# Q and K chunk loads moved from ScalarE's queue to SyncE's, ahead of the even output stores, and a third exponential buffer

## The chip, the cores and the metric

One Trainium2 chip, all 8 of its cores. Every core runs the same program on its own 1024 of the 8192 tokens; nothing is exchanged between cores. The metric is device time in microseconds (us) of the slowest core.

## The reference

```python
xn = _layernorm(x, axis=-1)                       # x: (2, 4096, 4096) float32
# attention inside each token, over the head dimension (D = 128, 32 heads, 8 kv heads)
q = jnp.einsum('bse,edh->bsdh', x, Wq) + bq
k = jnp.einsum('bse,edh->bsdh', x, Wk) + bk
v = jnp.einsum('bse,edh->bsdh', x, Wv) + bv
k = jnp.repeat(k, SCALE, axis=-1)                 # SCALE = 4
v = jnp.repeat(v, SCALE, axis=-1)
scores = jnp.einsum('bsdh,bseh->bsde', q, k) / np.float32(np.sqrt(D))
attn = jax.nn.softmax(scores, axis=-1)
out = jnp.einsum('bsde,bseh->bsdh', attn, v)
# ffn: y = x @ weight.T + bias, plus a rank-16 LoRA term chosen by the token's batch index
x = x + attn(xn) + ffn(xn)
```

For each token the scores are a 128 x 128 matrix over the head dimension, whose sum runs over the 8 kv heads once the four q heads of a group are added up.

## The kernel before

The kernel is written engine by engine, with semaphores set by hand. It has five stages.

Stage 1 normalises the 8 token tiles (128 tokens each) and transposes them into xnT. Stage 2 (L427) multiplies xnT with 48 weight blocks for q, k and v; stage 3 transposes q and k (L536) and writes them to a scratch tensor in DRAM, qkscr (L561). Stage 4 (L611) computes the ffn into ffno. The change touches none of them.

Stage 5 is the attention of the tokens and the assembly of the output. It is cut into 8 tiles of 128 tokens (NT = 8, index tt), each into 4 chunks of 32 tokens; `cki` counts the chunks from 0 to 31. The engines work as follows.

- Chunk loads. `qk_load(eng, cki)` (L702 to L708) issues two DMAs, one for q into qst (L704) and one for k into kst (L706), 64 KB each, with two buffers of each. Before the change ScalarE issues them: chunks 0 and 1 ahead of its work, and chunk `cki + 2` after the 8 exponentials of chunk `cki`.
- TensorE, for each chunk: 32 score matmuls in 8 groups of four (L775), into three PSUM buffers s_ps; then 64 matmuls (L792, L795) that multiply the exponentials with v, in two halves ("subs") of 16 tokens, into two PSUM buffers a_ps and b_ps. Before a sub it waits until VectorE has multiplied out the sub two before it (`vmark_mult[vs - 2]`). The text calls the score part S(cki) and the rest O(cki). TensorE's order is S(0), O(0), S(1), O(1) and so on.
- ScalarE: 8 exponentials per chunk (L820), from s_ps into ebf. ebf has two buffers, so chunk `cki` waits for O(`cki - 2`) (`ten_osub(cki - 2, 1)`).
- VectorE, in order: for each sub a reciprocal (L834) and a multiply into tmpa_full (L839); after each second sub, one quarter of the tile (32 tokens, index qq) is added to the input and to the ffn in xasm (L852, L858). The first of these adds in a tile waits until the whole input tile is in xasm (semaphore XS).
- xasm has three buffers of 128 x 4096 float32, one for each tile in turn (`tt % 3`; the first of them is called xasm_e). It holds the input tile on the way in and the finished output on the way out.
- SyncE stores quarters 0 and 2 of each tile (`emit_out`, L718), 512 KB each, as soon as VectorE has finished each (semaphore OD). That is all it does in stage 5.
- GpSimd stores quarters 1 and 3 (`emit_out1`, L734, semaphore OG) and loads the input tiles (L750), in two DMAs of 1024 KB. Its order is: for tile tt from 3 on, wait until all four stores of tile tt - 3 have landed (OD and OG), load tile tt, then issue the two stores of tile tt - 2.

All DMAs of x and of the output move runs of 32 float32, 128 bytes.

Of the kernel before, what the change touches and what calls it, by code (L numbers as in the profile page):

```python
# [16 lines left out]
P = 128  # L17
TPC = 1024
NT = TPC // P
# [14 lines left out]
def build(taps=DEBUG_TAPS, phases=5):  # L34
# [26 lines left out]
    with ExitStack() as ctx:  # L61
# [34 lines left out]
        BO = [S(ctx, nc, "BO0"), S(ctx, nc, "BO1")]  # L96
# [5 lines left out]
        SQ = S(ctx, nc, "SQ")  # L102
        TEN = S(ctx, nc, "TEN")
# [14 lines left out]
        @block.gpsimd  # L118
        def _(g):
            g.dma_start(out=id_sb[:], in_=id_d).then_inc(GQ.h, 16)  # L120
            g.dma_start(out=bq_sb[:], in_=bq_d).then_inc(GQ.h, 16)
            g.dma_start(out=bk_sb[:], in_=bk_d).then_inc(GQ.h, 16)
            g.dma_start(out=bv_sb[:], in_=bv_d).then_inc(GQ.h, 16)
            g.dma_start(out=fb_sb[:], in_=fb_d).then_inc(GQ.h, 16)
            g.dma_start(out=lsi_sb[:], in_=lsi_d).then_inc(GQ.h, 16)
            g.dma_start(out=bsel_sb[:], in_=bsel_d).then_inc(GQ.h, 16)
            GQ.n += 7 * 16
            for ft in range(2):
                g.dma_start(out=wsl[ft][:].rearrange("p (c f) -> p c f", f=P),
                            in_=wall[ft].rearrange("(c p) f -> p c f", p=P))\  # L130
                    .then_inc(WQ[ft].h, 16)
                WQ[ft].n += 16
# [445 lines left out]
        with nc.psum_tensor("f_ps0", [P, 512], F32) as f_ps0, \  # L578
# [53 lines left out]
            tap_xnT_sq = SQ.n  # L632
# [25 lines left out]
        ten_schunk = lambda ck: p5_ten0 + ck * 10 + 8  # L658
        ten_osub = lambda ck, sidx: p5_ten0 + ck * 10 + 8 + sidx + 1
# [16 lines left out]
        def qk_mark(cki):  # L676
            return 32 * (cki // 2 + 1)
# [7 lines left out]
        with ExitStack() as p5ctx:  # L685
            def p5sb(n_, s_):
                return p5ctx.enter_context(nc.sbuf_tensor(n_, s_, BF16, side="right"))
            qst = [p5sb(f"qst{i}", [NJ, 32 * P]) for i in range(2)]
            kst = [p5sb(f"kst{i}", [NJ, 32 * P]) for i in range(2)]
            ebf = [p5sb(f"ebf{i}", [P, 32 * P]) for i in range(2)]  # L690
            xasm = [xasm_e] + [
                p5ctx.enter_context(nc.sbuf_tensor(f"xasm{i}", [P, P * 32], F32, side="right"))
                for i in range(1, 3)]
# [8 lines left out]
            def qk_load(eng, cki):  # L702
                t0 = (cki // 4) * P + (cki % 4) * 32
                eng.dma_start(out=qst[cki % 2][:].rearrange("j (t d) -> j t d", t=32),  # L704
                              in_=scr5[0:8, t0:t0 + 32, :]).then_inc(QK[cki % 2].h, 16)
                eng.dma_start(out=kst[cki % 2][:].rearrange("j (t d) -> j t d", t=32),  # L706
                              in_=scr5[8:16, t0:t0 + 32, :]).then_inc(QK[cki % 2].h, 16)
                QK[cki % 2].n += 32  # L708

            @block.sync  # L710
            def _(sy):
                sy.wait_ge(SCA.h, p4_sca_end)
                if taps:
                    sy.wait_ge(SQ.h, tap_xnT_sq)

                def emit_out(tt, qq):
                    sy.wait_ge(VEC.h, vmark_q[(tt, qq)])
                    sy.dma_start(  # L718
                        out=out_d[tt * P + qq * 32: tt * P + (qq + 1) * 32, :]
                        .rearrange("t (d h) -> d t h", h=32),  # L720
                        in_=xasm[tt % 3][:, qq * 1024:(qq + 1) * 1024]
                        .rearrange("d (t h) -> d t h", h=32)).then_inc(OD[tt % 3].h, 16)
                    OD[tt % 3].n += 16

                for tt in range(NT):
                    emit_out(tt, 0)
                    emit_out(tt, 2)

# [32 lines left out]
            @block.tensor  # L761
            def _(t):
                t.wait_ge(SCA.h, p4_sca_end)
                for tt in range(NT):
                    for ck in range(4):
                        cki = tt * 4 + ck
                        t.wait_ge(QK[cki % 2].h, qk_mark(cki))
                        for g in range(8):
                            gidx = cki * 8 + g
                            if gidx >= 3:  # L770
                                pc, pg = divmod(gidx - 3, 8)
                                t.wait_ge(SCA.h, sca_exp(pc, pg))
                            for k4 in range(4):
                                ts = g * 4 + k4
                                mm = t.matmul(  # L775
                                    s_ps[gidx % 3][:, k4 * P:(k4 + 1) * P],
                                    kst[cki % 2][:, ts * P:(ts + 1) * P],
                                    qst[cki % 2][:, ts * P:(ts + 1) * P],
                                    start=True, stop=True)
                            mm.then_inc(TEN.h, 1)  # L780
                            TEN.n += 1
                        for ts in range(32):
                            sidx = ts // 16
                            vs = cki * 2 + sidx
                            if ts % 4 == 0:
                                t.wait_ge(SCA.h, sca_exp(cki, ts // 4))
                            if ts % 16 == 0 and vs >= 2:
                                t.wait_ge(VEC.h, vmark_mult[vs - 2])
                            tok = tt * P + ck * 32 + ts
                            vrep = vall[:, tok * 9:tok * 9 + 8].unsqueeze(2)\  # L790
                                .broadcast_to([P, 8, 4])
                            t.matmul(a_ps[vs % 2][:, (ts % 16) * 32:(ts % 16) * 32 + 32],  # L792
                                     ebf[cki % 2][:, ts * P:(ts + 1) * P], vrep,
                                     start=True, stop=True)
                            mmb = t.matmul(b_ps[vs % 2][:, ts % 16:ts % 16 + 1],  # L795
                                           ebf[cki % 2][:, ts * P:(ts + 1) * P],
                                           vall[:, tok * 9 + 8:tok * 9 + 9],
                                           start=True, stop=True)
                            if ts % 16 == 15:
                                mmb.then_inc(TEN.h, 1)  # L800
                                TEN.n += 1
            p5_ten_end = TEN.n

            @block.scalar
            def _(s):
                s.wait_ge(BO[0].h, 8 * 16)
                s.wait_ge(BO[1].h, 8 * 16)
                if taps:
                    s.wait_ge(SQ.h, tap_xnT_sq)
                qk_load(s, 0)  # L810
                qk_load(s, 1)
                for tt in range(NT):
                    for ck in range(4):
                        cki = tt * 4 + ck
                        for g in range(8):
                            gidx = cki * 8 + g
                            s.wait_ge(TEN.h, ten_sgrp(cki, g))
                            if g == 0 and cki >= 2:
                                s.wait_ge(TEN.h, ten_osub(cki - 2, 1))
                            s.activation(ebf[cki % 2][:, g * 512:(g + 1) * 512],  # L820
                                         s_ps[gidx % 3][:], AF.Exp).then_inc(SCA.h, 1)
                            SCA.n += 1
                        if cki + 2 < 4 * NT:
                            qk_load(s, cki + 2)
            p5_sca_end = SCA.n

            @block.vector
# [103 lines left out]
```

## Time and profile before

| | us |
|---|---|
| median of 3 runs | 1570.15 |
| lowest, highest of the 3 | 1566.07, 1659.24 |
| the profiled execution | 1567.01 |
| its span, core 3 (the slowest) | 1565.3 |
| spans of the 8 cores | 1557.6 to 1565.3 |

The span runs from a core's first instruction to its last. The profiled execution took 1.7 us more than the span of its slowest core, and 3.1 us less than the median. Engine names in the profile: PE is TensorE, PEld its weight loads, DVE VectorE, ACT ScalarE, POOL GpSimd, SP SyncE; ACTq and SPq are the sequencers of those engines, which issue DMAs. "L775" is line 775 of the kernel. Stage 5 runs from about 1277 us to the end.

### The profile page before, as it was taken

To read this page: it belongs to the slowest core of one execution; us is meant where nothing else is said; L and a number is where in the kernel's file an instruction comes from. 1 tells how busy PE (TensorE), PEld (TensorE's weight loads), DVE (VectorE), ACT (ScalarE), POOL (GpSimd) and SP (SyncE) were. 2 spreads that over 40 slices of the span, in tenths; PEclk is the share of its full clock that TensorE was granted. 3 is DMA by queue.
4 is the path that set the end of the run, shared out by engine and by line. 5 is a ranking of instruction groups with operands and counts; after the bars stand their busy time and mean duration, and the time that the engine had idled before them with its cause. 6 is when DMAs were issued, how large, how long until landed. Compare 5 with 4: busy or idle time off the path is not lost.

```text
span 1565.3 us, 20243 instructions; the slowest of 8 cores (1557.6 to 1565.3 us)
## 1 busy us (share of the span) xinstructions
PE 1380.6 (88%) x8705; PEld 693.4 (44%) x8705; DVE 217.0 (14%) x268; ACT 485.1 (31%) x504; POOL 212.5 (14%) x127
## 2 busy tenths in 40 slices
PE   2469999999999999999969999999999987678752
PEld 1234444444444444444434444444444446566641
DVE  5742000000000000000000000000000005545443
ACT  5830111011011123333343233233233345456541
POOL 1001111110111110111001011011101112122222
PEclk9999999999999999999959999999999985555555
DMA  9809877778877778877655876786787689889888
GB/s 253 232 1 101 81 77 71 71 78 81 81 78 70 71 78 81 81 77 71 67 108 54 81 78 61 77 81 65 70 81 73 64 107 129 129 124 137 123 126 127
DMA packets 440870, 144.77 MB, mean 92 GB/s; under 512 B 433408, under 2 KB 433440, under 8 KB 439584
## 3 DMA queue, kind: packets, MB, share of 16 engines
q0 software_dynamic: 340160, 109.92, 65.4%
q1 hardware_dynamic: 83584, 28.31, 8.4%
q10 hardware_dynamic: 17040, 5.24, 3.0%
q8 instruction: 71, 1.16, 0.3%
q14 instruction: 15, 0.12, 0.0%
HBM read 207.20 MB, written 20.97 MB: 146 GB/s over the span
## 4 chain that ended last, share of the span: by engine, by line
PE 75%; issue 10%; DMA 7%; ACT 4%; POOL 2%; DVE 1%; POOLq 0%; ACTq 0%; DVEq 0%; SPq 0%
PE qk_ps L427 43%; PE f_ps L611 29%; DMA out<-xasm 2%; ACT sqd L255 2%; DMA kst<-qkscr 2%; DMA out<-xasm_e 1%; DMA qkscr<-tsb 1%; ACT xnT L242 1%; PE f_ps L616 1%; PE tr_ps L284 1%; PE xa_ps L442 1%; DMA xasm<-x_in 1%; POOL xasm L750 1%; DMA xt<-x_in 1%; PE s_ps L775 1%
## 5 line engine op out<-in xcount | busy, mean ns | idle before, releaser
L427 PE MATMUL qk_ps<-xnT,wsl 128*128 128x512 bf16 x3072 | 665.7, 380 | 1.0 <-ACT xnT L242 0.9
L427 PEld LDWEIGHTS qk_ps<-xnT,wsl 128*128 128x128 bf16 x3072 | 301.0, 98 | 365.1 <-issue 4.4
L611 PE MATMUL f_ps<-xnT,wsl 128*128 128x512 bf16 x2048 | 449.7, 380 | 1.1 <-ACT tsb L551 1.1
L611 PEld LDWEIGHTS f_ps<-xnT,wsl 128*128 128x128 bf16 x2048 | 198.3, 98 | 250.2 <-issue 17.3
L643 ACT ACTIVATE ffno<-f_ps,fb_sb 128x512 f16<-128x512 f32 x64 | 152.5, 2630 | 298.9 <-PE f_ps L616 298.9
L834 DVE RECIPROCAL rdb<-b_ps 128x16 f32<-128x16 f32 x64 | 16.1, 252 | 1189.8 <-PE b_ps L795 1189.7
L775 PE MATMUL s_ps<-qst,kst 8*128 8x128 bf16 x1024 | 127.9, 300 | 47.8 <-DMA kst<-qkscr 42.1
L820 ACT ACTIVATE ebf<-s_ps 128x512 bf16<-128x512 f32 x256 | 129.2, 618 | 130.0 <-PE s_ps L775 129.9
L380 POOL DMA_DIRECT2D wsl<-wall x46 | 77.2, 1677 | 649.9 <-PE qk_ps L427 637.7
L466 ACT ACTIVATE qsks<-qk_ps,bqss 128x512 bf16<-128x512 f32 x16 | 36.8, 2536 | 367.2 <-PE qk_ps L427 367.2
L775 PEld LDWEIGHTS s_ps<-qst,kst 8*128 8x128 bf16 x1024 | 93.5, 128 | 75.6 <-issue 57.7
L594 POOL DMA_DIRECT2D wsl<-wall x32 | 53.6, 1676 | 457.8 <-PE f_ps L616 433.6
L284 PE MATMUL tr_ps<-id_sb,xn 128*128 128x128 bf16 x256 | 33.8, 302 | 63.9 <-DVE xn L231 25.5
L792 PE MATMUL a_ps<-vall,ebf 128*128 128x32 bf16 x1024 | 60.7, 188 | 31.8 <-DVE tmpa_full L839 27.8
L792 PEld LDWEIGHTS a_ps<-vall,ebf 128*128 128x128 bf16 x1024 | 56.8, 104 | 39.3 <-issue 39.2
L795 PE MATMUL b_ps<-vall,ebf 128*128 128x1 bf16 x1024 | 59.4, 165 | 2.3 <-issue 2.3
L482 ACT ACTIVATE vall<-qk_ps,bv_sb 128x512 bf16<-128x512 f32 x16 | 38.2, 2639 | 72.4 <-PE qk_ps L427 72.4
L482 ACT ACTIVATE qsks<-qk_ps,bk_sb 128x512 bf16<-128x512 f32 x16 | 36.7, 2528 | 73.8 <-PE qk_ps L427 73.8
L795 PEld LDWEIGHTS b_ps<-vall,ebf 128*128 128x128 bf16 x1024 | 57.1, 104 | 1.8 <-issue 1.7
L284 PEld LDWEIGHTS tr_ps<-id_sb,xn 128*128 128x128 bf16 x256 | 22.9, 129 | 74.6 <-issue 71.2
L839 DVE TENSOR_TENSOR tmpa_full<-a_ps,rdb 128x512 f32<-128x512 f32 x64 | 44.3, 692 | 6.7
L750 POOL DMA_DIRECT2D xasm<-x_in x10 | 27.6, 2756 | 108.7 <-issue 60.1
(67 smaller groups left out, 380.1 us busy)
## 6 DMA issues: line engine op xcount, KB each, us to landing
wsl<-wall POOLq DMA_DIRECT2D x80, 1024.0 KB, 10.1
xt<-x_in SPq DMA_DIRECT2D x7, 2048.0 KB, 13.6
xasm<-x_in POOLq DMA_DIRECT2D x10, 1024.0 KB, 13.1
xasm_e<-x_in POOLq DMA_DIRECT2D x6, 1024.0 KB, 14.2
out<-xasm SPq DMA_DIRECT2D x10, 512.0 KB, 10.0
out<-xasm POOLq DMA_DIRECT2D x10, 512.0 KB, 10.8
qkscr<-tsb SPq DMA_DIRECT2D x16, 256.0 KB, 2.6
out<-xasm_e SPq DMA_DIRECT2D x6, 512.0 KB, 8.6
```

The costliest lines, as they stand in the source:

```text
L284: tr = t.transpose(tr_ps[pair + b4 % 2][:, c * P:(c + 1) * P], xnt_[tt % 2][:, cc * P:(cc + 1) * P], id_sb[:])
L380: g.dma_start(out=wsl[ft % 2][:].rearrange("p (c f) -> p c f", f=P), in_=wall[ft].rearrange("(c p) f -> p c f", p=P))\
L427: mm = t.matmul(qk_ps[bank + half][:], wsl[ft % 2][:, c * P:(c + 1) * P], xnT[:, c * TPC + half * 512: c * TPC + (half + 1) * 512], start= ...
L482: s.activation(dst, qk_ps[bank + half][:], AF.Identity, bias=bias).then_inc(SCA.h, 1)
L594: g.dma_start(out=wsl[ft % 2][:].rearrange("p (c f) -> p c f", f=P), in_=wall[ft].rearrange("(c p) f -> p c f", p=P))\
L611: t.matmul(f_ps[bank + half][:], wsl[ft % 2][:, c * P:(c + 1) * P], xnT[:, c * TPC + half * 512: c * TPC + (half + 1) * 512], start=(c == ...
L643: s.activation(fv[:, half * 512:(half + 1) * 512, hh], f_ps[bank + half][:], AF.Identity, bias=fb_sb[:, hh:hh + 1]).then_inc(SCA.h, 1)
L775: mm = t.matmul(s_ps[gidx % 3][:, k4 * P:(k4 + 1) * P], kst[cki % 2][:, ts * P:(ts + 1) * P], qst[cki % 2][:, ts * P:(ts + 1) * P], start= ...
L792: t.matmul(a_ps[vs % 2][:, (ts % 16) * 32:(ts % 16) * 32 + 32], ebf[cki % 2][:, ts * P:(ts + 1) * P], vrep, start=True, stop=True)
L795: mmb = t.matmul(b_ps[vs % 2][:, ts % 16:ts % 16 + 1], ebf[cki % 2][:, ts * P:(ts + 1) * P], vall[:, tok * 9 + 8:tok * 9 + 9], start=True, ...
L820: s.activation(ebf[cki % 2][:, g * 512:(g + 1) * 512], s_ps[gidx % 3][:], AF.Exp).then_inc(SCA.h, 1)
L839: v.tensor_tensor(tmpa_full[:, sub * 512:(sub + 1) * 512] .rearrange("p (t h) -> p t h", h=32), a_ps[vs % 2][:].rearrange("p (t h) -> p t ...
```

## The change

It has three parts.

1. The chunk loads go from ScalarE to SyncE. Chunk `cki + 2` is issued once the scores of chunk `cki` are computed (`ten_schunk(cki)`); before, it was issued by ScalarE behind the exponentials of chunk `cki`.
2. SyncE's stores of quarters 0 and 2 come in a written order between those loads: the two of tile tt stand behind the load issued at chunk `4 * (tt + 2) + 3`. Those of tile 5 stand at chunk 31, and those of tiles 6 and 7 follow.
3. ebf gets a third buffer, and the exponentials of chunk `cki` wait for O(`cki - 3`).

```diff
-            ebf = [p5sb(f"ebf{i}", [P, 32 * P]) for i in range(2)]
+            ebf = [p5sb(f"ebf{i}", [P, 32 * P]) for i in range(3)]
...
-                for tt in range(NT):
+                sy.wait_ge(BO[0].h, 8 * 16)
+                sy.wait_ge(BO[1].h, 8 * 16)
+                qk_load(sy, 0)
+                qk_load(sy, 1)
+                for cki in range(4 * NT):
+                    if cki + 2 < 4 * NT:
+                        sy.wait_ge(TEN.h, ten_schunk(cki))
+                        qk_load(sy, cki + 2)
+                    if cki % 4 == 3 and cki // 4 >= 2:
+                        tt = cki // 4 - 2
+                        emit_out(tt, 0)
+                        emit_out(tt, 2)
+                for tt in (NT - 2, NT - 1):
                     emit_out(tt, 0)
                     emit_out(tt, 2)
...
             def _(s):
-                s.wait_ge(BO[0].h, 8 * 16)
-                s.wait_ge(BO[1].h, 8 * 16)
...
-                qk_load(s, 0)
-                qk_load(s, 1)
                 for tt in range(NT):
...
-                            if g == 0 and cki >= 2:
-                                s.wait_ge(TEN.h, ten_osub(cki - 2, 1))
-                            s.activation(ebf[cki % 2][:, g * 512:(g + 1) * 512],
+                            if g == 0 and cki >= 3:
+                                s.wait_ge(TEN.h, ten_osub(cki - 3, 1))
+                            s.activation(ebf[cki % 3][:, g * 512:(g + 1) * 512],
                                          s_ps[gidx % 3][:], AF.Exp).then_inc(SCA.h, 1)
                             SCA.n += 1
-                        if cki + 2 < 4 * NT:
-                            qk_load(s, cki + 2)
```

SyncE's instructions in stage 5 before: nothing but stores, each released by VectorE alone. xasm_e is the buffer of tiles 0, 3 and 6, xasm those of the others.

```order
L718 DMA out<-xasm_e 128x32x32 [waits SCA,VEC]
L718 DMA out<-xasm_e 128x32x32 [waits VEC]
L718 DMA out<-xasm 128x32x32 [waits VEC] x4
L718 DMA out<-xasm_e 128x32x32 [waits VEC] x2
L718 DMA out<-xasm 128x32x32 [waits VEC] x4
```

SyncE now, around the first stores (those of tile 0, in the buffer xasm_e). The load above them is that of chunk 13, issued when the scores of chunk 11 are done; the one under them is that of chunk 14.

```order
L704 DMA qst<-qkscr 8x32x128 [waits TEN]
L706 DMA kst<-qkscr 8x32x128
L718 DMA out<-xasm_e 128x32x32 [waits VEC] x2
L704 DMA qst<-qkscr 8x32x128 [waits TEN]
L706 DMA kst<-qkscr 8x32x128
```

The stores of tile 0 thus stand behind a wait for TensorE at chunk 11. GpSimd's order is unchanged: its load of tile 3 still waits for those stores to land.

The end of SyncE's list now: the load of chunk 31 (released by the scores of chunk 29), the stores of tile 5 (placed at chunk 31), and those of tiles 6 and 7.

```order
L704 DMA qst<-qkscr 8x32x128 [waits TEN]
L706 DMA kst<-qkscr 8x32x128
L718 DMA out<-xasm 128x32x32 [waits VEC] x2
L718 DMA out<-xasm_e 128x32x32 [waits VEC] x2
L718 DMA out<-xasm 128x32x32 [waits VEC] x2
```

Six stores now stand behind the last load. ScalarE before, at the start of stage 5:

```order
L704 DMA qst<-qkscr 8x32x128 [waits BO0,BO1]
L706 DMA kst<-qkscr 8x32x128
L704 DMA qst<-qkscr 8x32x128
L706 DMA kst<-qkscr 8x32x128
L820 ACTIVATE ebf<-s_ps 128x512 [waits TEN] x8
L704 DMA qst<-qkscr 8x32x128
L706 DMA kst<-qkscr 8x32x128
```

ScalarE now, in all of stage 5:

```order
L826 ACTIVATE ebf<-s_ps 128x512 [waits TEN] x256
```

Nothing stands between its exponentials any more.

## Rows read from the trace of the kernel before

**Rows 1.** The page: busy tenths, granted clock and DMA share in 40 slices of the span.

```profile
PE   2469999999999999999969999999999987678752
PEclk9999999999999999999959999999999985555555
DMA  9809877778877778877655876786787689889888
```

**Rows 2.** Waits of the whole span: us in total, times, longest us.

```profile
PE s_ps L775 <- DMA kst<-qkscr: 42.1, 13, 10.0
DVE xasm L852 <- DMA xasm<-x_in: 34.6, 3, 20.6
POOL xasm L750 <- DMA out<-xasm: 24.3, 3, 8.7
```

**Rows 3.** Timeline of POOL in stage 5: start us, us, engine, line, operation [idle before <-releaser].

```profile
1349.93 2.77 POOL L750 DMA_DIRECT2D xasm_e<-x_in  x1 [10.79 <-DMA out<-xasm_e]
...
1392.79 2.75 POOL L750 DMA_DIRECT2D xasm<-x_in  x1 [8.04 <-DMA out<-xasm]
...
1466.39 2.75 POOL L750 DMA_DIRECT2D xasm_e<-x_in  x1 [8.24 <-DMA out<-xasm_e]
1482.75 2.76 POOL L750 DMA_DIRECT2D xasm_e<-x_in  x1 [13.60 <-issue]
...
1494.54 1.69 POOL L734 DMA_DIRECT2D out<-xasm  x1 [7.35 <-issue]
1503.83 2.76 POOL L750 DMA_DIRECT2D xasm<-x_in  x1 [7.59 <-DMA out<-xasm]
...
1543.72 1.69 POOL L734 DMA_DIRECT2D out<-xasm_e  x1 [6.78 <-issue]
...
1556.61 1.69 POOL L734 DMA_DIRECT2D out<-xasm  x1 [9.52 <-issue]
```

**Rows 4.** Timeline of DVE in stage 5: first adds of tiles 4 and 6.

```profile
1418.01 1.23 DVE L852 TENSOR_TENSOR xasm<-xasm,tmpa_full 128x1024 f32<-128x1024 f32 x1 [2.47 <-DMA xasm<-x_in]
...
1494.39 1.23 DVE L852 TENSOR_TENSOR xasm_e<-xasm_e,tmpa_full 128x1024 f32<-128x1024 f32 x1 [19.50 <-DMA xasm_e<-x_in]
```

**Rows 5.** Timeline of ACT and its queue: chunks 0, 10, 11, 27, 31.

```profile
1284.53 4.02 ACT L820 ACTIVATE ebf<-s_ps 128x512 bf16<-128x512 f32 x8
...
1349.08 4.03 ACT L820 ACTIVATE ebf<-s_ps 128x512 bf16<-128x512 f32 x8 [2.46 <-PE s_ps L775]
...
1354.84 4.03 ACT L820 ACTIVATE ebf<-s_ps 128x512 bf16<-128x512 f32 x8 [1.74 <-PE s_ps L775]
...
1374.08 0.27 ACTq L704 DMA_DIRECT2D qst<-qkscr  x1
...
1504.09 0.27 ACTq L704 DMA_DIRECT2D qst<-qkscr  x1
1504.39 0.51 ACTq L706 DMA_DIRECT2D kst<-qkscr  x1
...
1539.73 4.03 ACT L820 ACTIVATE ebf<-s_ps 128x512 bf16<-128x512 f32 x8 [12.53 <-PE s_ps L775]
```

**Rows 6.** SP's stores (L718), all of stage 5: landing times.

```profile
DMA to landing us min/median/max: 7.5/9.5/16.9
```

**Rows 7.** DMA queues from 1240 to 1565 us: packets, MB, share of 16 engines' time.

```profile
q1 hardware_dynamic: 65792, 8.39, 19.4%
q10 hardware_dynamic: 16896, 4.20, 13.1%
```

**Rows 8.** Chain that ended last, before GpSimd's load at 1503.83: start us, us, what.

```profile
1503.14 0.69 issue
```

**Rows 9.** Windows: PE, PEld, DVE, ACT, POOL busy, granted clock, DMA share, GB/s.

```profile
1488.00:1494.00 6.00, 0.00 (x0) 0.00 (x0) 0.00 (x0) 0.00 (x0) 0.00 (x0) 0.50 1.02 167
...
1550.00:1556.00 6.00, 0.00 (x0) 0.00 (x0) 0.00 (x0) 0.00 (x0) 0.00 (x0) 0.50 0.97 132
```

More of the change, by code:

```diff
@@ L792, in _ @@
                             t.matmul(a_ps[vs % 2][:, (ts % 16) * 32:(ts % 16) * 32 + 32],
-                                     ebf[cki % 2][:, ts * P:(ts + 1) * P], vrep,
+                                     ebf[cki % 3][:, ts * P:(ts + 1) * P], vrep,
                                      start=True, stop=True)
                             mmb = t.matmul(b_ps[vs % 2][:, ts % 16:ts % 16 + 1],
-                                           ebf[cki % 2][:, ts * P:(ts + 1) * P],
+                                           ebf[cki % 3][:, ts * P:(ts + 1) * P],
                                            vall[:, tok * 9 + 8:tok * 9 + 9],
@@ L805, in _ @@
             def _(s):
-                s.wait_ge(BO[0].h, 8 * 16)
-                s.wait_ge(BO[1].h, 8 * 16)
-                if taps:
-                    s.wait_ge(SQ.h, tap_xnT_sq)
-                qk_load(s, 0)
-                qk_load(s, 1)
                 for tt in range(NT):
```

## The prediction

> **What bounds the kernel now.** I read the page by slices first. Until about 1277 us TensorE is nearly full at full clock, and nothing that the change touches lies there [rows 1]. In the last 8 slices (stage 5) PE falls to 5 to 8 tenths, its granted clock is at the lower of its two levels (1.2 GHz), and the DMA engines are 7 to 9 tenths busy. So stage 5, 288 us of the 1565.3, is the place.
>
> The waits come next [rows 2]. TensorE waits 42.1 us for chunk loads, but VectorE also waits 34.6 us for input tiles in xasm (and 19.5 us more for one in xasm_e, rows 4), and GpSimd waits for stores to land. The timeline of GpSimd orders these [rows 3]: it begins the input load of tiles 3, 4, 6 and 7 at 1349.93, 1392.79, 1466.39 and 1503.83 (tile 5 between them), and each first half is released by stores out of xasm. The late tiles follow each other at 37.4 us (1466.39 to 1503.83). A chunk that waits for nothing takes 5.76 us (1349.08 to 1354.84) [rows 5], a tile of four 23 us. In its second half stage 5 is therefore set by a loop through xasm: stores land, input loads, first add, next stores.
>
> Two anchors for the sums. X(tt) is the moment at which an input tile has landed: 1418.01 for tile 4, 1494.39 for tile 6 [rows 4]. T(cki) is the moment at which the scores of a chunk are done, close to the start of its last exponential, 3.5 us behind the first (7/8 of 4.03): T(0) = 1288.0, T(31) = 1543.2; where ScalarE's queue then issues a load it is read directly, T(11) = 1374.1 and T(27) = 1504.1 [rows 5]. In tile 6 the last scores follow the input by T(27) - X(6) = 9.7 us.
>
> **The change part by part.**
>
> *Loads leave ScalarE.* Two issues per chunk, 0.27 and 0.51 us [rows 5], 32 times, are 25 us of its queue; ScalarE waits for TensorE's scores before its next chunk anyway (the brackets of 1.74 to 12.53 us in rows 5), so that saves nothing. The load is released by the scores of chunk cki and not by the place behind eight exponentials: below 1 us earlier, taken as 0.
>
> *Third ebf buffer.* TensorE finishes O(cki - 2) before it begins S(cki - 1), so the wait removed is always met when S(cki) is done. 0 us, at both ends.
>
> *Stores deferred.* This is the term that counts. GpSimd may load tile tt only when the stores of tile tt - 3 have landed. SyncE used to issue its two as each quarter was finished. Now it issues them behind chunk 4(tt - 3 + 2) + 3 = 4tt - 1, the last chunk of tile tt - 1. So x(tt) can't start before T(4tt - 1), with nothing of tile tt - 1's scores left to hide it. On the other side, VectorE stands at the first add of tile tt, hence doesn't multiply out its third sub, hence TensorE can't begin O(4tt + 2), behind which S(4tt + 3) stands. The loop now runs through all four engines, and I add it from T(4tt - 1) to T(4tt + 3):
> - load of chunk 4tt + 1 in front: issue 0.8 us [rows 5], transfer 13.1% of 325 us over 32 chunks = 1.3 us [rows 7];
> - two stores in one queue: 19.4% of 325 us over 16 is 3.9 us of all engines for each [rows 7]; the shortest landing is 7.5 us [rows 6], so 3.6 us is latency: 3.6 + 2 x 3.9 + 0.4 of issue = 11.8. With the load 13.9 us. The bounds: 11.5 us if the load costs nothing, 20 us if the stores don't overlap and each takes the median 9.5;
> - GpSimd from landing to load: 0.7 us [rows 8];
> - the input load: 25.2 us for tile 4 (1392.79 to 1418.01), 28.0 us for tile 6 (1466.39 to 1494.39) [rows 3, 4]. I take 25.2, since SyncE's stores no longer run beside it;
> - X(tt) to T(4tt + 3): 9.7 us.
>
> The sum is 49.5 us per tile, for tiles 3 to 7: five times, 248 us. Before, T(11) to T(31) took 1543.2 - 1374.1 = 169.1 us. Loss 79 us.
>
> *What is gained.* Up to T(11) SyncE stores nothing, so chunk loads meet less traffic; tiles 1 and 2 have free buffers and their input waits for no store. Unhindered, T(11) would be 1288.0 + 11 x 5.76 = 1351.4; before it was 1374.1. The two are the bounds. I take 1356, since the competition that goes is SyncE's stores, while GpSimd's loads of tiles 1 and 2 remain. Gain 18 us. The 42.1 us of waits for chunk loads [rows 2] are mostly in this term: after T(11) TensorE is stopped by xasm whether a load is late or not.
>
> *Chunk loads behind stores.* The load issued at T(4tt), 5.8 us after the stores, shares their queue and lands no earlier than about 15.5 us after T(4tt - 1); S(4tt + 2) would start at 14. It costs 1 to 3 us there, hidden, because O(4tt + 2) waits for X(tt) at about 40. The trace of before has no such row, its loads being in a queue of their own (q10 beside q1) [rows 7]. The Trainium skill ("DMA: Bandwidth & Descriptors", section "Queues, rings and completion order") says that a DMA engine takes the rings that have work in turn, and one ring's descriptors in their order; by that a load placed behind two stores waits for all of both, which speaks against the move. It changes the sum by nothing while xasm is the longer wait.
>
> *The end.* At T(31) SyncE still has six stores to issue, tiles 5, 6 and 7, where before one of the 16 was left. GpSimd has three left after T(31), the first issued at 1543.72 and the last at 1556.61 [rows 3]. Nine stores of 0.524 MB are 4.7 MB; where only stores ran, 1550 to 1556 us, the engines moved 132 GB/s at a share of 0.97 [rows 9]: 36 us, and 2 us until the end. T(31) to the end: 38 us, bounds 28 (SyncE's six alone, 24 and the latency of 3.6) and 42. Before it was 1565.3 - 1543.2 = 22.1. Loss 16 us.
>
> Sum: T(31) = 1356 + 248 = 1604; span 1604 + 38 = 1642 us; the same as 1565.3 - 18 + 79 + 16. The profiled execution took 1.7 us more than its span: 1643.7. I give 1644 us; by the median of before, 3.1 us above the profiled execution, it would be 1647. Against 1570.15 that is 4.7% slower.
>
> **The rivals.**
>
> *Transfers that meet no others run faster (the case on the other side).* If the loop's loads and stores shrink once they stand alone, it decides in the input load. From 1488 to 1494 the engines moved 167 GB/s at full share [rows 9], so 1.05 MB is 6.3 us, and the second half of tile 6 took 11.6 us from issue (1482.75) to X, 5.3 of them before that rate. If both halves overlapped: 5.3 + 12.6 = 17.9 us. With 11.5 for the stores the loop is 9.7 + 11.5 + 0.7 + 17.9 = 39.8; 1351.4 + 199 + 28 = 1578.4, with 1.7 it is 1580 us: not slower by 2%. The load would have to fall below about 20 us with all else at its low bound. For it: 20% of the DMA time in late tiles is free. Against: GpSimd issues the second half only 13 to 16 us after the first (1466.39, 1482.75), as if it waited for the first; I give 8%. The Trainium skill ("DMA: Bandwidth & Descriptors", section "Anatomy of one DMA") fits a DMA of GpSimd as 2.0 us and bytes over 436 GB/s, an estimate of 4.4 us for 1 MB, which would make the loop shorter than before; this trace disagrees, with 11.6 us for the half at 1482.75.
>
> *GpSimd's own queue stays the bound.* If the deferred stores land before GpSimd's own, only the start of tile 3's load moves, from 1349.93 to 1356 + 14.6 = 1371, and tiles go on at 37.4. T(31) = 1371 + 25 + 4 x 37.4 + 9.7 = 1555, the end 1593, 1595 us. Against: GpSimd's last store of a tile was issued at 1494.54, at X(6), and had landed when its load began at 1503.83, thus 9.3 us behind X, while the new store lands at X + 9.7 + 13.9 = 23.6. 5%.
>
> *Stores in one queue don't overlap, and the input load stays at 28.* Stores and load of the chunk 22 us: 9.7 + 22 + 0.7 + 28 = 60.4; 1356 + 302 + 38 + 1.7 = 1698 us. For it: 28.0 is the later measurement, and the longest store took 16.9 us [rows 6]. Against: both were taken with three queues at work. 12%.
>
> **How the numbers follow.** Forecast 75%, the rivals 8, 5 and 12%. The forecast's own range: the loop 47.5 to 52.5 us (five times, -10 to +15), T(11) -4 to +10, the end -8 to +4: 1625 to 1668. The range takes in half the way to the slowest case and most of the second rival: 1600 to 1682. A difference within 2%, about what a measurement of this kernel can tell from no change, ends at 1602: the first two rivals but for a remnant, 0.11. Faster by over 2% needs the loop below 33 us with the end as forecast: 0.01. Slower: 0.88.
>
> **What would show it.** Right, if after T(11) every input load is released by a store of SyncE, the loads of tiles 3 to 7 begin about 49 us apart, VectorE waits for xasm five times and 20 us or more each, and the DMA share after 1380 us falls to about 0.6 between the tiles and is full in the last 35 us. The waits for kst should fall before T(11). ScalarE's busy time stays. Wrong, if the input loads begin before the last chunk of the tile ahead, if their spacing stays near 38 us, or if they land in under 20 us.

## The result and the profile after

| | before | after |
|---|---|---|
| median, us | 1570.66 (10 runs) | 1635.41 (10 runs) |
| ratio to before, 95% interval | | 1.042 (1.0395 to 1.0445) |
| span of the slowest core, profiled execution | 1565.3 (core 3) | 1631.5 (core 5) |

Two of the ten runs of each kernel were slow ones (1659 and 1668 us, 1738 and 1858 us), and the ratio compares the means of the other eight, so it isn't quite the quotient of the medians.

The changed kernel is 4.2% slower. The prediction gave 1644 us, a range of 1600 to 1682, and 88% for slower.

The page by slices of the changed kernel, which answers to [rows 1]:

```profile
PE   2479999999999999999699999999999779444551
PEclk9999999999999999999699999999999755555555
DMA  9719888887777777877646788767788674767689
```

The first 31 slices are much as before. In the last ones PE stands at 4 to 5 tenths where it had 5 to 8, and the DMA row, 8 or 9 in the last eight slices before (the prediction read 7 to 9), dips to 4, 6 and 7 and is full again only at the end. Engines and transfers now wait for each other.

The waits of the changed kernel (us in total, times, longest), against [rows 2]:

```profile
PE a_ps L804 <- DVE tmpa_full L843: 120.2, 5, 24.7
DVE xasm L856 <- DMA xasm<-x_in: 87.9, 3, 29.8
POOL xasm L762 <- DMA out<-xasm: 58.4, 3, 20.0
POOL xasm_e L762 <- DMA out<-xasm_e: 57.6, 2, 38.1
DVE xasm_e L856 <- DMA xasm_e<-x_in: 57.5, 2, 29.2
PE s_ps L787 <- DMA kst<-qkscr: 15.8, 4, 10.0
```

VectorE waits five times for an input tile, 145.4 us in all (54.1 before); each time TensorE stands behind it, 120.2 us. GpSimd waits five times for a store. TensorE's waits for chunk loads fell from 42.1 to 15.8 us. From T(0) to T(11) they fell from 17.4 to 5.4 us, and that is the gain which the prediction expected there; behind T(11) they fell from 19.5 to 0.4 us, which is worth nothing beside the waits for input tiles. The very first one grew, from 5.3 to 10.0 us.

Here is the loop of one tile, read across three timelines of the changed kernel. First SyncE at chunk 11 (start us, us, line, operation):

```profile
1371.34 0.26 SPq L704 DMA_DIRECT2D qst<-qkscr  x1
1371.65 0.49 SPq L706 DMA_DIRECT2D kst<-qkscr  x1
1372.23 4.43 SPq L718 DMA_DIRECT2D out<-xasm_e  x2
1377.11 4.01 SPq L704 DMA_DIRECT2D qst<-qkscr  x1
```

The first row is T(11); the third is the two stores of tile 0, whose quarters VectorE had finished at 1302.5 and 1314.0. Then GpSimd, the input loads of tiles 3 to 7, against [rows 3]:

```profile
1384.22 2.76 POOL L762 DMA_DIRECT2D xasm_e<-x_in  x1 [38.08 <-DMA out<-xasm_e]
1397.63 2.76 POOL L762 DMA_DIRECT2D xasm_e<-x_in  x1 [10.64 <-issue]
...
1430.37 2.76 POOL L762 DMA_DIRECT2D xasm<-x_in  x1 [19.21 <-DMA out<-xasm]
...
1478.61 2.76 POOL L762 DMA_DIRECT2D xasm<-x_in  x1 [19.96 <-DMA out<-xasm]
...
1525.68 2.75 POOL L762 DMA_DIRECT2D xasm_e<-x_in  x1 [19.57 <-DMA out<-xasm_e]
...
1572.12 2.76 POOL L762 DMA_DIRECT2D xasm<-x_in  x1 [19.17 <-DMA out<-xasm]
```

They begin 46.2, 48.2, 47.1 and 46.4 us apart, 47.0 in the mean, against 37.4 late in the kernel before; before each first half GpSimd waits 19 to 38 us for a store of SyncE. Last VectorE, the first adds of tiles 3 and 7, against [rows 4]:

```profile
1409.32 1.23 DVE L856 TENSOR_TENSOR xasm_e<-xasm_e,tmpa_full 128x1024 f32<-128x1024 f32 x1 [29.22 <-DMA xasm_e<-x_in]
...
1599.29 1.23 DVE L856 TENSOR_TENSOR xasm<-xasm,tmpa_full 128x1024 f32<-128x1024 f32 x1 [29.76 <-DMA xasm<-x_in]
```

So for tile 3: stores from 1371.34, input load at 1384.22 (12.9 us), tile landed at 1409.32 (25.1 us), and T(15) = 1418.98 (9.7 us), where SyncE issues its next load. The windows of the changed kernel, one per loop (PE, PEld, DVE, ACT, POOL busy, granted clock, DMA share, GB/s):

```profile
1384.00:1430.00 46.00, 21.99 (x360) 17.89 (x358) 16.76 (x24) 14.98 (x31) 8.90 (x4) 0.50 0.72 104
1430.00:1479.00 49.00, 24.58 (x431) 20.19 (x430) 16.75 (x24) 17.28 (x35) 9.28 (x5) 0.50 0.69 98
```

In a loop TensorE is busy 22 to 25 us of 46 to 49, and the DMA engines 0.7 of the time: neither is the bound, the chain between them is.

### The profile page after: what moved, and what is told of

It reads as the page before. It is cut to its first block, busy times and chain, and to the rows that moved or that the text cites. A ratio compares the mean times of both kernels' runs of the same rounds, so it can differ in the third digit from the quotient of the medians.

```text
span 1631.5 us, 20272 instructions; the slowest of 8 cores (1622.3 to 1631.5 us)
## 1 busy us (share of the span) xinstructions
PE 1379.9 (85%) x8705; PEld 692.9 (42%) x8705; DVE 216.6 (13%) x268; ACT 485.2 (30%) x504; POOL 212.5 (13%) x127
## 4 chain that ended last, share of the span: by engine, by line
PE 73%; DMA 13%; issue 6%; ACT 4%; POOL 1%; DVE 1%; SPq 0%; POOLq 0%; ACTq 0%; DVEq 0%
PE qk_ps L427 38%; PE f_ps L611 27%; PE s_ps L787 3%; DMA wsl<-wall 3%; DMA xasm<-x_in 2%; DMA out<-xasm 2%; DMA kst<-qkscr 2%; DMA xasm_e<-x_in 1%; PE a_ps L804 1%; ACT sqd L255 1%; DMA out<-xasm_e 1%; DMA bsel_sb<-bsel 1%; DMA qkscr<-tsb 1%; ACT xnT L242 1%; PE f_ps L616 1%
## 5 line engine op out<-in xcount | busy, mean ns | idle before, releaser
L427 PEld LDWEIGHTS qk_ps<-xnT,wsl 128*128 128x128 bf16 x3072 | 300.7, 98 | 370.1 <-issue 10.9
L804 PE MATMUL a_ps<-vall,ebf 128*128 128x32 bf16 x1024 | 60.3, 188 | 120.2 <-DVE tmpa_full L843 120.2
L787 PE MATMUL s_ps<-qst,kst 8*128 8x128 bf16 x1024 | 128.0, 300 | 25.1 <-DMA kst<-qkscr 15.8
## 6 DMA issues: line engine op xcount, KB each, us to landing
xasm<-x_in POOLq DMA_DIRECT2D x10, 1024.0 KB, 13.7
out<-xasm POOLq DMA_DIRECT2D x10, 512.0 KB, 10.9
```

The lines of the kernel that those rows point to most:

```text
L427: mm = t.matmul(qk_ps[bank + half][:], wsl[ft % 2][:, c * P:(c + 1) * P], xnT[:, c * TPC + half * 512: c * TPC + (half + 1) * 512], start= ...
L787: mm = t.matmul(s_ps[gidx % 3][:, k4 * P:(k4 + 1) * P], kst[cki % 2][:, ts * P:(ts + 1) * P], qst[cki % 2][:, ts * P:(ts + 1) * P], start= ...
```

## The experiments

Twelve experiments ran, on three chips: ten kernels, one of them twice, and the changed kernel once more. Each ratio is to runs of the kernel before on the same chip. Chips differ by some us, and in the profiles the last ffn activations, ahead of stage 5, begin anywhere from 1277 to 1290 us; so kernels are compared by their ratios. Where parts of stage 5 are compared, its length is counted in the profiled execution from the start of ScalarE's second last ffn activation (the last ffn matmul is done then) to the end of the span: 287.9 us before, 349.8 us after.

**1. The deferral alone.**

```diff
-                for tt in range(NT):
+                for cki in range(4 * NT):
+                    if cki + 2 < 4 * NT:
+                        sy.wait_ge(TEN.h, ten_schunk(cki))
+                    if cki % 4 == 3 and cki // 4 >= 2:
+                        tt = cki // 4 - 2
+                        emit_out(tt, 0)
+                        emit_out(tt, 2)
+                for tt in (NT - 2, NT - 1):
                     emit_out(tt, 0)
                     emit_out(tt, 2)
```

> The kernel before with one part of the change: SyncE's stores are placed as in the changed kernel (behind the scores of chunk 4(tt+2)+3), while the chunk loads stay on ScalarE and ebf keeps two buffers. Theory (loop through xasm: stores, input load, first add, last scores of the tile): nearly the whole loss is here; input loads of tiles 3 to 7 begin 47 us apart, time about 1628 us, that is the changed kernel's 1635 less some 5 to 7 us for its later first chunk load and for the load in front of the stores. Rival (chunk loads that share SyncE's queue with the stores cost the time): back at the time of before, 1571 us.

Measured 1626.14 us, ratio 1.0371 (1.033 to 1.0413). Its input loads, in GpSimd's timeline:

```profile
1377.87 2.77 POOL L757 DMA_DIRECT2D xasm_e<-x_in  x1 [36.14 <-DMA out<-xasm_e]
...
1422.56 2.75 POOL L757 DMA_DIRECT2D xasm<-x_in  x1 [18.09 <-DMA out<-xasm]
...
1563.63 2.76 POOL L757 DMA_DIRECT2D xasm<-x_in  x1 [19.07 <-DMA out<-xasm]
```

(1563.63 - 1377.87) / 4 = 46.4 us apart, where 47 were expected. Most of the loss, 3.7 of 4.2%, is here with the chunk loads still on ScalarE.

**2. The move alone, stores in time.**

```diff
-                    if cki % 4 == 3 and cki // 4 >= 2:
-                        tt = cki // 4 - 2
-                        emit_out(tt, 0)
-                        emit_out(tt, 2)
-                for tt in (NT - 2, NT - 1):
-                    emit_out(tt, 0)
-                    emit_out(tt, 2)
+                    if cki >= 1 and (cki - 1) % 2 == 0:
+                        emit_out((cki - 1) // 4, (cki - 1) % 4)
```

> The changed kernel (chunk loads on SyncE, third ebf buffer), but SyncE stores each even quarter behind the load that follows it (the quarter of chunk c behind the load issued at the scores of chunk c+1) and not two tiles later. Theory: the loop through xasm goes back to GpSimd's queue, 37 to 38 us per tile; time about 1575 us (before, plus 4 to 5 us for the first chunk load that waits for the last ffn activation). Rival (shared queue): stays above 1610 us.

Measured 1573.7 us, ratio 1.0025 (1.0009 to 1.0041), and the input loads of tiles 3 to 7 begin 37.4 us apart (1361.73 to 1511.24 over four), as expected. With the stores back at their time the loss is down to 0.25%, about 4 us, though loads and stores still share a queue; experiment 8 finds a later start of that size. The rival falls as the explanation of the 4%.

**3. The third ebf buffer alone.** The diff is the ebf part of the change, on the kernel before.

> The kernel before with the third ebf buffer alone. All theories: 1571 us within 4, since O(cki-2) is done before S(cki) in TensorE's own order. If it were the addresses in SBUF or the wait that matter, it would move by over 5 us.

Measured 1569.36 us, ratio 0.9995 (0.9983 to 1.0007): nothing.

**4. Same order, one more buffer.**

```diff
-                for i in range(1, 3)]
+                for i in range(1, 4)]
-                nc.sbuf_tensor("tmpa_full", [P, 4096], F32, side="right"))
+                nc.sbuf_tensor("tmpa_full", [P, 2048], F32, side="right"))
...
-                    if tt >= 3:
-                        g.wait_ge(OD[tt % 3].h, od_mark(tt - 3))
-                        g.wait_ge(OG[tt % 3].h, od_mark(tt - 3))
+                    if tt >= 4:
+                        g.wait_ge(OD[tt % 4].h, od_mark(tt - 4))
+                        g.wait_ge(OG[tt % 4].h, od_mark(tt - 4))
```

> The changed kernel with its deferred stores and its loads on SyncE, but four xasm buffers and not three, so that an input load waits for stores that are placed one tile earlier (room is made by two ebf buffers and a half-size tmpa_full). Theory: the deferral then costs nothing in the loop; the waits of VectorE for xasm fall from 145 us to below 60, time 1545 to 1585 us. Rival (shared queue): stays at 1625 to 1640, since queues and order are unchanged.

Measured 1585.6 us, ratio 1.0094 (1.0059 to 1.0129), 0.6 us above the upper edge of what was expected. Its waits:

```profile
PE s_ps L787 <- DMA kst<-qkscr: 82.3, 12, 14.3
...
DVE xasm L856 <- DMA xasm<-x_in: 11.2, 3, 5.3
DVE xasm_e L856 <- DMA xasm_e<-x_in: 2.5, 1, 2.5
```

Placement and queues are those of the changed kernel; the buffer that the stores free has a spare. To make room ebf has two buffers again, which experiment 3 shows to be worth nothing, and tmpa_full has half its size, which was not tried alone. Three quarters of the loss go, and VectorE's waits with it (145.4 to 13.7 us). But a new wait stands in their place: 82.3 us for chunk loads. SyncE's timeline in this kernel shows why:

```profile
1406.72 4.99 SPq L718 DMA_DIRECT2D out<-xasm  x2
1412.87 12.16 SPq L704 DMA_DIRECT2D qst<-qkscr  x1
```

The load behind the two stores takes 12.16 us to issue, where one takes 0.26 us alone. By the Trainium skill ("DMA: Bandwidth & Descriptors", section "Queues, rings and completion order") one ring's descriptors are taken in their order, and rings of different queues in turn; the runs agree in so far as the waits for chunk loads fall when these have another queue (experiment 5), and the trace adds that here SyncE itself stood still, with everything behind.

**5. The same with the chunk loads on ScalarE** (the `qk_load` lines of the change undone).

> As e4_four_xasm (four xasm buffers, SyncE's stores deferred, two ebf buffers, half-size tmpa_full), with the chunk loads back on ScalarE's queue. Theory A (with the loop through xasm gone, the stores ahead of a chunk load in SyncE's queue are the next wait: 82.3 us for kst in e4): waits for kst fall to 40 us or less, time 1555 to 1572 us. Theory B (the waits for kst come from full DMA engines): 1580 to 1590 us as e4.

Measured 1574.91 us, ratio 1.0035 (1.002 to 1.005), 0.6% below experiment 4. Its waits:

```profile
DVE xasm L857 <- DMA xasm<-x_in: 55.4, 3, 19.6
PE s_ps L782 <- DMA kst<-qkscr: 24.0, 11, 5.3
...
DVE xasm_e L857 <- DMA xasm_e<-x_in: 12.7, 1, 12.7
```

The wait for chunk loads falls from 82.3 to 24.0 us: theory A's cause, at a time 3 us over its range. By the ratios the step is worth 9 us. Some 5 of them are not the queue: with the loads on ScalarE the first exponential also comes sooner after the ffn (7.1 us against 12.8, see experiment 8). So the queue has a cost of its own, but a small one, some 4 us here, where the loop through xasm has slack; most of the 58 us came back as waits for input tiles (13.7 to 68.1).

**6. Stores two chunks earlier** (`cki % 4 == 3` to `cki % 4 == 1`).

> The changed kernel with the stores of tile tt placed behind chunk 4(tt+2)+1 and not +3, two chunks (11.5 us) earlier. Theory: the loop closes over six chunks and no longer binds (T(4tt+3) = T(4tt-3) + 47.7, so 30 us per tile), GpSimd's queue of 37 us per tile is the bound again: about 1580 us. Rival (loads behind stores in SyncE's queue): stays above 1615. A third way, a plain shift: 5 times 11.5 us less, 1578 us, can't be told from the theory by the time, but by the spacing of the input loads (36 us in it with VectorE waiting as before for xasm).

Measured 1601.84 us, ratio 1.0181 (1.0158 to 1.0204): neither. GpSimd's timeline:

```profile
1377.87 2.76 POOL L762 DMA_DIRECT2D xasm_e<-x_in  x1 [24.72 <-DMA out<-xasm_e]
...
1457.66 2.77 POOL L762 DMA_DIRECT2D xasm<-x_in  x1 [9.02 <-DMA out<-xasm]
...
1494.48 2.75 POOL L762 DMA_DIRECT2D xasm_e<-x_in  x1 [8.55 <-DMA out<-xasm_e]
...
1531.40 2.77 POOL L762 DMA_DIRECT2D xasm<-x_in  x1 [7.83 <-DMA out<-xasm]
```

The late spacing is 36.9 us, as in the kernel before, and the waits ahead of it are 8 to 9 us as there. They end with stores of GpSimd's own; SyncE's stores hold back only the loads of tiles 3 and 4 (24.7 and 12.8 us). From tile 5 on the loop has let go, and GpSimd's queue is the bound, as the theory said; VectorE still waits five times, 92.0 us in all. What the expectation missed is the two ends. Counted from the last ffn activations (1289.82 here, 1277.38 before), the load of tile 3 begins at 88.1 us and not at 72.6, 15.5 us later, of which 4.9 are the later first exponential; no later tile wins that back. And from the last input load to the end it takes 67.6 us where it took 61.5, for stores still to be made up. These two make up the difference in stage 5, 21.3 us (309.2 against 287.9); the ratio says 28 us, and the rest is open.

**7. SyncE held at chunks 30 and 31.** The prediction read the change so that the stores of tile 5 wait for T(31). In the code the wait is inside `if cki + 2 < 4 * NT`, so at chunks 30 and 31 there is none. This kernel has it.

```diff
-                    if cki + 2 < 4 * NT:
-                        sy.wait_ge(TEN.h, ten_schunk(cki))
+                    sy.wait_ge(TEN.h, ten_schunk(cki))
+                    if cki + 2 < 4 * NT:
```

> The changed kernel, with SyncE also waiting for the scores of chunks 30 and 31, so that the stores of tiles 5 and 6 are held until chunk 31 as the prediction had read it. Prediction's working: 38 us from the last scores to the end, the input of tile 7 lands 2 us sooner for want of competition; time about 1649 us, 13 over the changed kernel. Rival: the DMA engines catch up the backlog under the last scores, time within 4 us of the changed kernel's 1635.

Measured 1650.48 us, ratio 1.0499 (1.0475 to 1.0523) against 1.042 of the changed kernel. SyncE's timeline:

```profile
1610.58 10.64 SPq L718 DMA_DIRECT2D out<-xasm  x2
1621.31 13.05 SPq L718 DMA_DIRECT2D out<-xasm_e  x2
1634.45 7.15 SPq L718 DMA_DIRECT2D out<-xasm  x2
```

Six stores from 1610.58, the last scores, and the span ends at 1647.0: 36.4 us, where the prediction had 38. By the ratios the wait costs 0.8%, 12 us, where 13 were expected.

**8. The first chunk loads ahead of the wait**, twice, the second time beside the changed kernel on one chip.

```diff
-                sy.wait_ge(SCA.h, p4_sca_end)
...
                 sy.wait_ge(BO[0].h, 8 * 16)
                 sy.wait_ge(BO[1].h, 8 * 16)
+                sy.wait_ge(TEN.h, p4_ten_end)
                 qk_load(sy, 0)
                 qk_load(sy, 1)
+                sy.wait_ge(SCA.h, p4_sca_end)
```

> The changed kernel with the loads of chunks 0 and 1 issued when the last ffn matmul is done, ahead of SyncE's wait for the last ffn activation. Theory: the first scores start 4 to 5 us earlier and all that follows, since the loop hangs on them: about 1630.5 us. Rival: the later start is hidden, 1635 us.

Measured 1636.79 us, ratio 1.0395 (1.0373 to 1.0417); by that time alone it can't be told from the changed kernel, whose interval it touches.

> The changed kernel once more, as the measure for e12 on the same chip: 1.042 of the kernel before.

Measured 1643.97 us, ratio 1.0475 (1.046 to 1.0491), above the 1.042 that was expected: on this chip the same kernel loses 0.5% more against the kernel before.

> The kernel of e7 once more (loads of chunks 0 and 1 ahead of the wait for the last ffn activation), beside the changed kernel on the same chip. Theory: 4 to 5 us faster than e11 (0.3%), from last ffn matmul to first exponential 8.5 us and not 11.8. Rival: no difference in time, because the loop takes the gain back.

Measured 1632.66 us, ratio 1.0401 (1.0384 to 1.0418), so 11 us or 0.7% below its companion. ScalarE's timeline of the changed kernel in that pair, then of the one with the early loads:

```profile
1287.71 4.70 ACT L643 ACTIVATE ffno<-f_ps,fb_sb 128x512 f16<-128x512 f32 x2 [9.69 <-PE f_ps L616]
1298.29 1.28 ACT L826 ACT_TABLE_LOAD   x1 [5.88 <-PE s_ps L787]
1299.59 0.60 ACT L826 ACTIVATE ebf<-s_ps 128x512 bf16<-128x512 f32 x1
```

```profile
1286.57 4.70 ACT L643 ACTIVATE ffno<-f_ps,fb_sb 128x512 f16<-128x512 f32 x2 [9.69 <-PE f_ps L616]
1292.20 1.28 ACT L824 ACT_TABLE_LOAD   x1 [0.93 <-PE s_ps L785]
1293.49 3.05 ACT L824 ACTIVATE ebf<-s_ps 128x512 bf16<-128x512 f32 x6
```

From the last ffn activations to the first exponential 11.9 and 6.9 us (8.5 in the first trace of the early loads): 5.0 us are the start. The spans of this pair differ by 10.4 us, 1642.2 and 1631.8, and all of it is there by T(11), 1381.0 and 1370.8: 1.1 us ahead of stage 5, the 5.0, and some 4 more between the first exponential and T(11), where TensorE waits 11.8 and 9.2 us for chunk loads. Why these 4 arise is open. The first pair of traces gave 5.5 us for stage 5 (349.8 against 344.3). The direction is shown, the size only as 4 to 11 us.

**9. All stores on SyncE, GpSimd loads alone**, once with the chunk loads on SyncE (each store behind the load that follows its chunk, and the early first loads), once with them on ScalarE as in the kernel before. The second reads:

```diff
                 for tt in range(NT):
-                    emit_out(tt, 0)
-                    emit_out(tt, 2)
+                    for qq in range(4):
+                        emit_out(tt, qq)
...
-                        g.wait_ge(OG[tt % 3].h, od_mark(tt - 3))
...
-                    if tt >= 2:
-                        emit_out1(tt - 2)
-                emit_out1(NT - 2)
-                emit_out1(NT - 1)
```

> As the changed kernel, with the first loads early, but all four stores of a tile are issued by SyncE, each behind the load that follows its chunk, and GpSimd issues the input loads alone. Theory (in the kernel before GpSimd's own queue of two loads and two stores, 37 us per tile, closes the loop through xasm): the pace falls to what the DMA engines can carry, about 31 us per tile, time 1535 to 1550 us, faster than both kernels. Rival (stores and chunk loads in one queue slow each other): 1565 us or more.

Measured 1566.55 us, ratio 0.9951 (0.9933 to 0.9969): half a per cent below the kernel before, but 17 us over the range of the theory, and where the rival had it.

> The kernel before (chunk loads on ScalarE, two ebf buffers), but SyncE issues all four stores of a tile as each quarter is finished, and GpSimd issues the input loads alone. Theory A (what slows e8_stores_on_sync is the chunk loads that stand behind stores in SyncE's queue: 76.8 us of waits for kst there): waits for kst fall below 45 us, input loads 31 to 32 us apart, time 1545 to 1557 us. Theory B (in e8 the DMA engines themselves are full, share about 1.0, and the queue of a load does not matter): 1560 to 1570 us, spacing 34 us, waits for kst about as in e8.

Measured 1554.74 us, ratio 0.989 (0.9863 to 0.9918): the fastest kernel here. GpSimd's first halves of its last three tiles, and windows of the same kernel (columns as above):

```profile
1420.93 2.75 POOL L749 DMA_DIRECT2D xasm<-x_in  x1 [14.25 <-issue]
...
1455.94 2.75 POOL L749 DMA_DIRECT2D xasm_e<-x_in  x1 [14.53 <-issue]
...
1487.26 2.75 POOL L749 DMA_DIRECT2D xasm<-x_in  x1 [11.88 <-issue]
```

```profile
1400.00:1450.00 50.00, 33.22 (x568) 27.35 (x568) 25.52 (x36) 22.95 (x46) 8.26 (x3) 0.50 0.98 140
1450.00:1500.00 50.00, 34.84 (x578) 28.32 (x576) 25.53 (x36) 24.75 (x49) 8.26 (x3) 0.50 0.99 137
```

None of the input loads of tiles 3 to 7 waits for a store any more, VectorE never waits for input, and the DMA share is 0.98: in this kernel the transfers themselves are the bound, at 33.6 us per tile (1352.90 to 1487.26 over four). Theory A had the time; on the spacing (31 to 32 us) B was nearer; waits for kst, 57.8 us, lie between both. Both causes are at work. The two kernels start stage 5 within about 1 us of each other and differ by 0.6%, some 9 us. What tells them apart is the issuing engine of the chunk loads, the place of the stores in SyncE's list, and a third ebf buffer, which experiment 3 shows to be worth nothing. With the chunk loads on SyncE the pace is nearly the same, 34.1 us per tile at a DMA share of 0.99 to 1.03; 8 of the 10 us between the spans lie behind the last input load (75.5 us to the end against 67.7), where TensorE waits 10.9 and 6.1 us for chunk loads.

## Why the prediction was right

*The mechanism* holds at each step of the loop. Input loads of tiles 3 to 7 begin when SyncE's stores land, VectorE waits 28 to 30 us for each, TensorE behind it. Experiments 1 and 2 show that it is the deferral and not the move, experiment 4 that it acts through the xasm buffers. Between the tiles the DMA share is 0.7, where 0.6 was forecast, and in the last 31 us it is 0.98.

*Loads off ScalarE, third buffer: 0.* Right for the buffer (0.9995). For the loads one thing was missed, below.

*The loop, 49.5 us.* Measured 47.4: (T(27) - T(11)) / 4 = (1560.8 - 1371.3) / 4. The input load, 25.2, was 25.1 us for tile 3 and 25.4 to 27.2 later; X to the last scores, 9.7, was 9.7 for tiles 3 to 6; for tile 7 it was 12.9, because the last four score matmuls began 3.1 us late, for a reason that the profile doesn't show. The term that was too large is load and two stores with GpSimd's wake, 14.6: it took 11.4 to 12.9 us. That overcharged four loops by 8.6 us and tile 7's way to its input by 1.3.

*Start of the loop, T(11) = 1356.* It was 1371.3, late by 15.3 us. Of these, T(0) at 1297.0 and not 1288.0 is 9.0: 4.3 in an earlier stage that the change doesn't touch (the last ffn activations began at 1281.69 on core 5 and at 1277.38 on core 3 before; in the unchanged stage 4 of experiments 1 and 3 it is 1281.7 and 1283.3 too), and 4.7 in the step that was missed: SyncE waits until the last ffn activation is done before it issues the first loads, while ScalarE's sequencer used to issue them before that activation even began. Experiment 8 shows it. The rest, 6.3 us, is the gain up to T(11), of which two thirds came: T(11) - T(0) is 74.3 us, unhindered 63.4, before 86.1, so 11.8 us were gained and 18 were taken. TensorE's waits for chunk loads account for the gain (17.4 to 5.4 us); what else keeps the stretch 11 us above the unhindered one was not tried.

*Chunk loads behind stores: hidden.* Right in the changed kernel (15.8 us of waits, fewer than before). As "1 to 3 us late" it was too small: the issue alone is held for 4.0 us there and for 12.2 in experiment 4.

*The end, 38 us.* This is the step that failed, by a misreading of the code and not by its working. T(31) to the end was 19.4 us, because SyncE, without a wait at chunks 30 and 31, issued four of the six stores from 1573.46, under the input load of tile 7:

```profile
1573.46 5.14 SPq L718 DMA_DIRECT2D out<-xasm  x2
1578.69 12.06 SPq L718 DMA_DIRECT2D out<-xasm_e  x2
1601.91 12.62 SPq L718 DMA_DIRECT2D out<-xasm  x2
```

From that input to the end it took 32.2 us (1599.29 to 1631.5) and not 9.7 + 38 = 47.7: 15.5 us too much in the forecast. Experiment 7 puts the wait where the prediction saw it and gives 36.4 us.

Together: 1642 + 15.3 - 8.6 - 1.3 - 15.5 = 1631.9, and the span is 1631.5. So the closeness of the total owes something to luck: a start that was too early by 15 us and an end that was too long by 15 us cancelled, and the 10 us that are left are the overcharged loop. The loop, which carries the verdict, was right within 5%. The forecast's own range, 1625 to 1668, is also narrower than what its three terms add up to, 1622 to 1673; the measured time lies in both.

*The rivals.* The loop that shrinks when alone: the input load stayed at 25 to 27 us, not 18. GpSimd's queue as the bound: no, but that is what experiment 6 makes from tile 5 on, at ratio 1.018 (the rival had 1595 us). Stores that don't overlap: no, from T to the input load, with the chunk load in front and GpSimd's wake, it took at most 12.9 us, where this rival had 22.7.

## What to carry to other kernels

A store is not finished work when its buffer is awaited by a load: before moving or delaying it, follow the buffer round (store, next load, first use, next store), add up one turn, and compare it with the time per tile of every engine. Where a turn closes through the very step that releases the store, the whole latency of store and load is paid on every tile, whatever the busy shares say. And a wait that is removed uncovers the next: here the input buffer hid the queue behind the stores, and GpSimd's mixed list of loads and stores hid full DMA engines.

## What was not expected of the hardware

The first chunk loads, in the timeline of the kernel before and in that of the changed one:

```profile
1277.38 2.48 ACT L643 ACTIVATE ffno<-f_ps,fb_sb 128x512 f16<-128x512 f32 x1 [9.68 <-PE f_ps L616]
1277.54 0.49 ACTq L704 DMA_DIRECT2D qst<-qkscr  x1
...
1279.37 2.71 ACT L643 ACTIVATE ffno<-f_ps,fb_sb 128x512 f16<-128x512 f32 x1
```

```profile
1286.57 0.34 SPq L704 DMA_DIRECT2D qst<-qkscr  x1
```

SyncE's sequencer stood still on a small load queued behind two 512 KB stores: 12.16 us for an issue of 0.26 us (experiment 4), 4.01 us in the changed kernel. ScalarE's sequencer issued the DMA at 1277.54. In its list two activations stand ahead of it: that of 1277.38 still had over 2 us to run, and that of 1279.37 had not begun. The same DMA in SyncE's list, behind a semaphore wait for the last activation, was issued 4.9 us after the first of the two last activations began (1286.57 against 1281.69).
